# A four-head delta-rule attention turn: the former turn's norm and output projection move to level 5, the last turn's gates move to levels 3 and 4

## The diff under test

The norm's column sum of the former turn (tail step 5) is now issued between the product and the growth products of level 5, on TensorE and on ScalarE (logarithm and exponential directly behind `pcopy` and `pack`). The output projection (step 6) goes behind level 5, into the upper half of a growth bank, and no longer between the two growth products of level 6; VectorE adds it to the residual in level 0 of the turn after. In the last turn the second-last turn's gates (`pt0`, `pt1`) are computed in levels 0 and 1, its own gates (`gt0`, `gt1`) in levels 3 and 4 with their silu in level 4, `vt1` stands in level 6, the two short warm stretches are gone, and so are two table loads behind the turn. ScalarE's splitting of routes for the second feed-forward layer moves from level 4 to level 5.

```diff
-WARM_START, WARM_TURNS, WARM_ROUTER, WARM_SHORT, WARM_KEYS = 10, 18, (1, 5), 4, 18
+WARM_START, WARM_TURNS, WARM_ROUTER, WARM_KEYS = 10, 18, (1, 5), 18
-LAST = [(["kt0"], [], []), (["pt0"], [], []), (["pt1"], [], []), ([], [], ["vt0"]), (["vt1"], [], []),
-        (["gt0"], [], []), (["gt1"], [], [])]
+LAST = [(["kt0", "pt0"], [], []), (["pt1"], [], []), ([], [], []), (["gt0"], [], ["vt0"]), (["gt1"], [], []),
+        ([], [], []), (["vt1"], [], [])]
+        def wo_bank():
+            return pb[DG[0]][:, W:2 * W]
 # ScalarE, turn(q), level l
-                    if l == 0 and q >= 1:
+                    if l in (0, LEVELS - 2) and q >= 1:
                         tail(q - 1, l)
...
                         if q >= 1:
                             silu_gate(q - 1)
+                        if q == NQ - 1:
+                            silu_gate(q)
...
-                    if q == NQ - 1 and l == 4:
+                    if q == NQ - 1 and l == LEVELS - 2:
                         act.wait_ge(S["pj_full"], ITEM_AT[NQ - 2, "v1"] + 1)
                         for i in range(2):
                             split_routes(1, i)
...
-                    if l >= 1 and q >= 1:
+                    if 1 <= l < LEVELS - 2 and q >= 1:
                         tail(q - 1, l)
...
             for q in range(NQ):
                 turn(q)
-            act.preload_act_table_set("silu_and_others")
-            silu_gate(NQ - 1)
-            act.preload_act_table_set("natural_log_exp_and_others")
             back(NQ - 1)
 # VectorE
-                    V.tensor_tensor(x_res[:, OUT, :], x_res[:, OUT, :], pb[TL][:, 0:D], ALU.add).then_inc(S["wo_acc"], 1)
+                    V.tensor_tensor(x_res[:, OUT, :], x_res[:, OUT, :], wo_bank(), ALU.add).then_inc(S["wo_acc"], 1)
...
-                    if q >= 1 and l >= 1:
+                    if q >= 1 and 1 <= l < LEVELS - 1:
                         tail(q - 1, l - 1)
...
                         if l >= 1:
                             turn_inverses(q, l, g)
+                        if q >= 1 and l == LEVELS - 2 and g == 0:
+                            tail(q - 1, l)
                         if prep and l == 5:
                             norm(q + 1, g)
+                    if q >= 2 and l == 0:
+                        tail(q - 2, LEVELS - 1)
...
-                    if q >= 1 and l == LEVELS - 1:
-                        tail(q - 1, l)
...
             for q in range(NQ):
                 turn(q)
+            tail(NQ - 2, LEVELS - 1)
 # TensorE, growth(q, l, g), then tail(q, s)
+                if l == 1 and g == 0 and q >= 2:
+                    pe.wait_ge(S["wo_acc"], q - 1)
...
-                    if q >= 1:
-                        pe.wait_ge(S["wo_acc"], q)
...
                 if s == 6:
                     pe.wait_ge(S["on_made"], n)
+                    pe.wait_ge(VW_UPD[0], grown(q + 1, LEVELS - 1))
                     for h, _, _ in heads:
-                        last = MM(pb[TL][:, 0:D], gate[par][:, h, :], wo[par][:, h * D:(h + 1) * D],
+                        last = MM(wo_bank(), gate[par][:, h, :], wo[par][:, h * D:(h + 1) * D],
                                   start=h == 0, stop=h == QH - 1)
...
 # TensorE, turn(q), level l
                     elif q >= 1:
                         tail(q - 1, l)
+                    if q >= 1 and l == LEVELS - 2:
+                        tail(q - 1, l)
                     for name in before:
                         item(q, name)
-                    if q == NQ - 1 and l >= LEVELS - 2:
-                        pe.wait_ge(S["pj_free"], ITEM_FREED[q, "vt1"])
-                        warm(WARM_SHORT, PJ[0])
                     for g in range(2):
...
                         if g == 0:
-                            if q >= 1 and l == LEVELS - 1:
-                                tail(q - 1, l)
                             for name in between:
                                 item(q, name)
                     if q >= 1 and 1 <= l < LEVELS - 1:
-                        tail(q - 1, l)
+                        tail(q - 1, l + (l == LEVELS - 2))
```

More of the change, by code:

```diff
@@ L1808, in kept @@
                 pe.wait_ge(S["s_ev"], so_far(NQ - 1, g))
+                if g == 0:
+                    pe.wait_ge(S["wo_acc"], NQ - 1)
                 for j, h in enumerate((2 * g, 2 * g + 1)):
```

## The computation

```python
x = x + 0.5 * ffn(layernorm(x))      # 8 experts of rank-8 factors, router, shared expert
x = x + attn(layernorm(x))
x = x + 0.5 * ffn(layernorm(x))

# attn: 16 heads, key and value width 128
def step(S, inp):                    # one token, one head
    S = S * ge_t[..., None]          # decay of each key channel
    kv = einsum('bhk,bhkv->bhv', k_t, S)
    S = S + einsum('bhk,bhv->bhkv', k_t, (v_t - kv) * b_t[..., None])
    o_t = einsum('bhk,bhkv->bhv', q_t, S) * scale
on = o * rsqrt(mean(o * o, -1, keepdims=True) + EPS) * o_norm_w
on = on * silu((x @ Wg + bg).reshape(B, T, H, Dv))
return on.reshape(B, T, H * Dv) @ Wo
```

## Baseline

| | |
|---|---|
| median of 3 runs | 378.65 us (378.01 to 378.89) |
| profiled execution | 378.46 us, span of its slowest core 376.6 us |
| spans of the eight cores | 373.5 to 376.6 us |
| granted TensorE clock, mean of a core | 0.982 to 0.991 |
| PE busy | 340.8 us, 91% |
| DVE, ACT, POOL busy | 251.9 us (67%), 182.3 us (48%), 157.3 us (42%) |
| chain that ended last, by engine | PE 66%, ACT 12%, DVE 12%, issue 5%, POOL 4% |
| granted clock in 40 slices, tenths | 9689999999999999999999989999999999999999 |

### Its profile

How to read it: one execution, slowest core, us unless ns; L and a number is a source line. 1 busy time by engine, 2 the same in 40 slices (tenths; PEclk the granted TensorE clock), 3 DMA queues, 4 the chain that set the end, 5 groups by cost and what they waited for, 6 DMA issues and landing times.

```text
span 376.6 us, 6369 instructions; the slowest of 8 cores (373.5 to 376.6 us)
## 1 busy us (share of the span) xinstructions
PE 340.8 (91%) x2139; PEld 300.8 (80%) x2139; DVE 251.9 (67%) x683; ACT 182.3 (48%) x379; POOL 157.3 (42%) x291
## 2 busy tenths in 40 slices
PE   5988999999997888979999899899888899979996
PEld 4767888888877778769887589787678888969995
DVE  2465445444599999967999667997767553454643
ACT  1242222111488568675588647595742847233110
POOL 8602112000006976619757339585199544002100
PEclk9689999999999999999999989999999999999999
DMA  7999997000025101512003210000012399000000
GB/s 175 225 325 325 289 326 196 39 2 0 3 46 150 30 0 58 146 31 77 2 1 78 92 57 0 1 2 3 3 54 56 100 289 279 13 3 0 2 2 14
DMA packets 13679, 32.87 MB, mean 87 GB/s; under 512 B 3408, under 2 KB 7248, under 8 KB 12112
## 3 DMA queue, kind: packets, MB, share of 16 engines
q1 hardware_dynamic: 13648, 32.47, 30.4%
HBM read 32.34 MB, written 0.13 MB: 86 GB/s over the span
## 4 chain that ended last, share of the span: by engine, by line
PE 66%; ACT 12%; DVE 12%; issue 5%; POOL 4%; POOLq 0%; ACTq 0%; DVEq 0%
PE pb L1616 8%; PE pb L1847 7%; PE pb L1705 7%; PE pb L1733 5%; PE pb L1618 4%; PE pb L1720 3%; PE pb L1642 3%; PE pb L1641 3%; PE pb L1603 2%; ACT arena L772 2%; DVE arena L1335 2%; DVE arena L1402 2%; PE pb L1852 2%; PE pb L1799 2%; PE pb L1860 2%
## 5 line engine op out<-in xcount | busy, mean ns | idle before, releaser
L640 POOL TENSOR_TENSOR arena<-arena 128x256 f32<-128x256 f32 x56 | 40.1, 737 | 51.2 <-ACT arena L900 28.5
L1402 DVE SCALAR_TENSOR_TENSOR arena<-pb,arena 128x255 f32<-128x255 f32 (+2 forms) x144 | 50.7, 423 | 7.5 <-ACT arena L839 7.5
L1705 PE MATMUL pb<-arena 128*128 128x192 f32 x224 | 46.7, 333 | 2.2 <-POOL arena L619 2.2
L616 POOL TENSOR_TENSOR arena<-arena 128x256 f32<-128x256 f32 x56 | 39.1, 698 | 18.3 <-PE pb L1705 18.3
L1733 PE MATMUL pb<-arena 128*128 128x128 f32 x192 | 33.3, 290 | 8.9 <-ACT arena L772 8.6
L1616 PE MATMUL pb<-arena 128*128 128x256 f32 (+1 forms) x192 | 39.5, 328 | 1.2 <-DVE arena L1119 1.2
L1733 PEld LDWEIGHTS pb<-arena 128*128 128x128 f32 x192 | 27.8, 193 | 14.2 <-ACT arena L772 11.7
L1705 PEld LDWEIGHTS pb<-arena 128*128 128x128 f32 x224 | 35.7, 190 | 4.0 <-POOL arena L619 3.5
L1847 PE MATMUL pb<-xnT,arena 128*128 128x256 f32 (+1 forms) x192 | 38.3, 345 | 0.6 <-ACT xnT L699 0.6
L1847 PEld LDWEIGHTS pb<-xnT,arena 128*128 128x128 f32 x192 | 31.6, 190 | 3.6 <-ACT xnT L699 0.9
L1720 PEld LDWEIGHTS pb<-arena 128*128 128x128 f32 x192 | 25.2, 191 | 11.5 <-issue 6.0
(11 more groups left out here) (220 smaller groups left out, 737.8 us busy)
## 6 DMA issues: line engine op xcount, KB each, us to landing
arena<-expert_w SPq DMA_DIRECT2D x12, 1088.0 KB, 17.8
arena<-head_w SPq DMA_DIRECT2D x4, 1536.0 KB, 9.5
arena<-expert_scale SPq DMA_DIRECT2D x12, 320.0 KB, 13.9
arena<-gate_w SPq DMA_DIRECT2D x4, 514.0 KB, 4.3
arena<-out_w SPq DMA_DIRECT2D x4, 512.5 KB, 4.7
arena<-route_w SPq DMA_DIRECT2D x12, 144.0 KB, 13.6
arena<-head_w SPq DMA_DIRECT2D x4, 256.0 KB, 3.4
shw<-shared_gu SPq DMA_DIRECT2D x1, 704.0 KB, 5.5
```

The lines of the kernel that those rows point to most:

```text
L616: nc.gpsimd.tensor_tensor(k2[:, :, 0:2 * nb], k2[:, :, 0:2 * nb], first.unsqueeze(3).broadcast_to([P, 2, 2 * nb, m]), ALU.mult).then_inc(S ...
L640: nc.gpsimd.tensor_tensor(r2, r2, by.unsqueeze(3).broadcast_to([P, QH, nb, m]), ALU.mult).then_inc(S["kr_scaled"], 1)
L1402: V.scalar_tensor_tensor(out=whole, in0=shifted_in, scalar=small[:, hp, h, 4 * z + i:4 * z + i + 1], in1=whole, op0=ALU.mult, op1=ALU.add) ...
L1705: last = MM(bank[:, hh].rearrange("p z (n m) -> p z n m", m=m), krp[l % 2][:, h, :], later, start=True, stop=True)
```

## Measured

New time over old: 0.9824, so faster.

The kernel took 371.37 us (median of 4 runs, 370.76 to 373.3) beside 378.42 us before (median of 4): ratio 0.9824, 95% interval 0.9806 to 0.9843, 7.05 us less.

The account below looks back on a forecast made before the run. TensorE, busy 91% of the span, was taken to bound the turns. 4.2 us between turns + 3.0 in the last turn - 0.3 for gates = 6.9 us, 371.7 us; predicted 371.6 us, range 369.3 to 374.3.

Parts of the forecast that it names:

- Between the turns: Turn 2, and turn 1 with the same order: next turn's keys product at 270.1 instead of 272.26, 2.1 us for each.
- Level 6's growth: Between the turns: growth should start about 0.4 us earlier, though level 6's product ends about 0.5 us later.
- ScalarE's keys: Ahead of the next turn's keys product: two copies in 1.14 us behind `pcopy`, ending just in time.
- The last turn: Last turn up to `u0`: 3.0 us gained with level 5's share, less 0.3 us taken back by gates.
- Level 5: Last turn: about 0.6 us gained, with the norm instead of gates and warm products ahead of growth.
- What follows from level 5's growth to `u0`: Last turn: 2.4 us gained; norm, gates, warm stretch and 0.42 us of idle go, `vt1` and a wait come in.
- the term for `vt1` and the wait for `pcopy`: Last turn, behind level 5: both come in and cost 0.65 us together.
- The gates in levels 3 and 4: Last turn: gates longer than the gaps that they fill take back 0.3 us.
- The rival: Last turn and end: without warm products the clock falls, costing about 10 us, time 382 us; held unlikely, slower 0.03.
- a possible extra of 1.3 us: Turn 1: a clock dip that goes away would give another 1.3 us, outside the sum.

## Review

### Why the prediction was right

The main cause is TensorE's order ahead of each turn's first product, as forecast: the former turn's projection no longer stands between level 6's growth products, and its norm fills a wait in level 5. The distance from one keys product to the next fell from 51.1 to 49.3 us in two turns. With the projection alone put back it was 50.4 to 50.5 us and the kernel took 375.05 us instead of 371.4. So of about 1.85 us for each turn some 1.15 us belong to the projection's place and 0.7 us to the norm's.

Point by point, 371.6 us forecast and 371.37 measured:

- **Between the turns, 2.1 us for each of two forecast, 1.9 and 1.8 measured.** The mechanism held: the norm came into the wait for `pcopy` (it starts 0.94 us ahead of growth), and its logarithm and exponential no longer delay level 6's `pcopy`, for which ScalarE now waits 0.83 us. Two sizes were off. Level 6's growth was to start 0.4 us earlier and starts 0.23 us earlier (48.14 us behind the former keys product, beside 48.37). And the keys product was to follow it after 1.0 us and follows after 1.13 us, 0.14 us behind the end of ScalarE's keys, which were to end just in time. In the last turn, where no keys are waited for, the next product starts 1.00 us behind the same growth products, so TensorE's order would allow it about 0.1 us earlier.
- **The last turn, 2.7 us net forecast, 2.33 measured** (44.58 to 42.25 us from the last keys product to `u0`). Level 5 brought 0.33 us and not 0.6: the norm had to wait 0.36 us for ScalarE's copy of the output, which the forecast left out, and growth waits for the norm behind it. What follows from level 5's growth to `u0` brought 2.09 us and not 2.4: of the missing 0.3 us, 0.18 us is the term for `vt1` and the wait for `pcopy`, which was 0.65 us and came to 0.83 (1.72 us from level 6's product to growth, 0.89 of them the product). The gates in levels 3 and 4 took back 0.08 us and not 0.3.
- **The parts taken as a sum.** The forecast added a term for the turns and one for the last turn, which comes near only when both are made. With the last turn's part alone it shrank by 0.6 us (the kernel took 377.4 us), since level 6's `pcopy` stood behind the norm's functions and level 6 gained next to nothing. With the turns' part alone the last turn grew by 0.3 us, and 1.9 us were lost behind it (376.2 us). Together they bring 2.33 us there, without a loss behind.
- **The step that was missing: ScalarE behind the last turn.** No term of the forecast stood for the silu and its two table loads that leave this place. With them alone put back the kernel took 374.8 us: TensorE waited 2.27 us for the eviction of `u0`, and its clock fell behind it. In the kernel before, `u0` came late enough to hide them, so their move saves nothing there by itself, but it is what lets the rest of the gain through.
- **The clock.** The rival feared that without the warm products the clock falls, for 382 us (its 28 us at 0.7 of the clock would cost 12 us, where it said 10; nothing here hangs on that). With them put back the kernel took 372.3 us and the last turn 1.28 us more, while the stretch behind it stayed at 59.7 us on six cores. The other way round, a fall that was there went away. Before, five of eight cores ran some 3.4 us of turn 1 at half clock, which cost them 1.65 us each; after, none did. The forecast named this as a possible extra of 1.3 us and kept it out of the sum.

So the total is closer than its terms, and that was luck. The order of work brought 1.89 + 1.82 + 2.33 = 6.04 us where 6.9 were forecast. On the mean of the cores the rest is the clock: 1.65 us on five of eight is 1.03 us in turn 1, and 0.65 us lies behind the last turn, where the other three cores lost as much before; ahead of the turns the profiled execution lost 0.36 us. That is 7.36 us by these rounded terms, and the mean of the spans fell by 7.37 us (375.16 to 367.79). An order priced 0.9 us too high and some 1.3 us from the clock that were left out nearly cancelled. Of the latter the 0.65 us behind the last turn can't be credited to the change: with the warm products put back, or VectorE's addition, two cores each fell there again, and with the projection put back three did.

What stays open is why the clock fell in turn 1. It did on eleven of the sixteen cores profiled with the old order, and on none of the 48 with the norm in level 5. With the old order TensorE waits 0.2 and then 1.36 us ahead of level 6's growth, and the fall began about 1 us behind the end of the second. But turn 2 has the same order and the same waits, and none of those sixteen cores fell there. With the projection alone put back it waits 1.07 and 0.68 us there, and no core fell in turn 1. So the length of the waits is no sufficient account, and no run changed them alone.

### What to carry to other kernels

Look for what the next stage's first product stands behind in program order, and for the waits one level earlier that can take this work; measure from that product to its next occurrence, since such distances agreed within 0.1 us where totals moved by over 1 us. Before a chain is shortened on one engine, list what the other engines do in its shadow: a shadow of 3.2 us of table loads and silu turned into a wait of 2.27 us once TensorE came early. Warm products are work; where the engine is already kept busy they cost what they take, here 1.28 us of 1.78.

### What the runs showed of the hardware

The clock fell behind some waits and not behind others. Behind the 2.27 us wait for `u0`'s eviction the granted clock fell to half on eight of eight cores, behind one of 1.87 us in the same place on three of eight, and without such a wait, as after the change, on none of eight. Behind the 1.36 us wait of the old order it fell on eleven of sixteen cores in turn 1 and on none of them in turn 2. In every fall seen in the turns and behind `u0`, up to the last microseconds of the kernel, it came back after some 3.4 us. A fall in turn 1 costs 1.65 us, and the cores of one execution differ in it though they run the same program. These are TensorE's two levels, 1.2 and 2.4 GHz: eight products of 128 columns took 2.08 us at the lower one beside 1.16 us.

A switch of ScalarE's function table cost 1.28 us and nothing more: with the silu behind the turn it started 0.01 us behind the end of the load, and the two loads with the silu between them took 3.23 us (305.62 to 308.85). The Trainium skill, "ScalarE: Activation LUTs", section "What ACT_TABLE_LOAD costs", states about 1283 ns for the load and about 1380 ns for a drain, 2.66 us for each switch. By that page the three would be estimated at 5.95 us. The trace agrees with its load and shows no drain here; the measurement decides.
